# Bias table in four quarters ahead of the transposes, logits in four parts, and the experts' bookkeeping moved within the first heads

## What was changed

The constant masks are laid out in four quarters of 32 partitions with 576 columns each, the embedding is loaded four times (once for each quarter of the partitions, each row twice side by side), and each quarter's product runs on its own 32 x 32 part of the array. Two such groups, of 512 and of 64 columns, stand ahead of the first transpose; two copies and four stores replace five copies and two stores. The logits are four tasks of four token tiles each, and the values' tasks of the front begin one or two maxima earlier. `choose` moves from the end of the front to behind block 0 of the first chunk. `owners` joins `places` behind block 4, with the tile numbers copied into PSUM beforehand. The maxima of the second chunk are spread otherwise over the first chunk's blocks.

```diff
-IDENT, TRI, RANK, THR, TILES = GW, GW + P, GW + 2 * P, GW + 2 * P + E, GW + 2 * P + E + T
+QUARTERS = P // NB
+GQ = GW // QUARTERS
+IDENT, TRI, RANK, THR, TILES = GQ, GQ + P, GQ + 2 * P, GQ + 2 * P + E, GQ + 2 * P + E + T
-FIRST_MAXES = (2, 2, 2, 2, 2, 3, 3)
+FIRST_MAXES = (2, 1, 3, 3, 2, 3, 2)
-FRONT = [(QRY, 0, 0), (KEY, 0, 0), (KEY, 1, 2), (KEY, 2, 4), (KEY, 3, 6), (QRY, 1, 8), (VAL, 0, 10),
-         (VAL, 1, 12), (LOGITS, 0, 13), (VAL, 2, 14), (VAL, 3, 15)]
+FRONT = [(QRY, 0, 0, 0), (KEY, 0, 0, 1), (KEY, 1, 2, 2), (KEY, 2, 4, 3), (KEY, 3, 6, 0), (QRY, 1, 8, 1), (VAL, 0, 9, 2),
+         (VAL, 1, 10, 3), (LOGITS, 0, 11, 0), (VAL, 2, 12, 1), (LOGITS, 1, 13, 0), (VAL, 3, 14, 2), (LOGITS, 2, 15, 0),
+         (LOGITS, 3, 16, 0)]
...
-            sp.dma_start(masks[:, :], consts[0:NB, 0:GW]).then_inc(consts_in, 16)
-            sp.dma_start(relb[:, :], rel_emb).then_inc(consts_in, 16)
+            sp.dma_start(masks[:, :], consts[:, 0:GQ]).then_inc(consts_in, 16)
+            for r in range(QUARTERS):
+                sp.dma_start(relb[NB * r:NB * (r + 1), :, :],
+                             rel_emb.unsqueeze(1).to_broadcast([NB, NB // H, H])).then_inc(consts_in, 16)
             load_x(ARRIVAL[1])
...
-            sp.wait_ge(g_copied, 3)
-            sp.dma_start(g_dram[:, 0:WE], g_max).then_inc(g_out, 16)
-            sp.wait_ge(g_copied, 5)
-            sp.dma_start(g_dram[:, WE:GW], g_near).then_inc(g_near_out, 16)
-            sp.wait_ge(g_out, 16)
+            sp.wait_ge(g_copied, 2)
+            for r in range(QUARTERS):
+                sp.dma_start(g_dram[:, GQ * r:GQ * (r + 1)], g_sb[NB * r:NB * r + H, :]).then_inc(g_out, 16)
+            sp.wait_ge(g_out, 16 * QUARTERS)
...
-                pe.matmul(mb[0:H, n % 2, 0:width], relb[:, :], masks[:, a:a + width],
-                          start=True, stop=True).then_inc(g_ready, 1)
+                for r in range(QUARTERS):
+                    own = slice(NB * r, NB * (r + 1))
+                    mm = pe.matmul(bank[own, 0:b - a], relb[own, :, :].rearrange("p n h -> p (n h)"), masks[own, a:b],
+                                   start=True, stop=True, tile_position=(NB * r, NB * r))
+                mm.then_inc(g_ready, 1)
...
-                for t in range(T):
+                for t in range(TC * m, TC * (m + 1)):
                     mm = pe.matmul(bank[:, t * E:(t + 1) * E], xnT[:, t * P:(t + 1) * P], rw[:, :], start=True, stop=True)
...
+            pe.wait_ge(consts_in, 16 * (1 + QUARTERS))
+            table(0, QB, mb[:, 0, :])
+            table(QB, GQ, mb[:, 1, :])
             pe.wait_ge(ident_in, 16)
             turned(0)
-            pe.wait_ge(consts_in, 32)
-            for n in range(3):
-                table(n)
             turned(1)
             pe.wait_ge(w_in[0], 48)
             front_task(0)
-            table(3)
-            table(4)
             turned(2)
             front_task(1)
             turned(3)
...
             def expert_tiles():
...
+                dve.tensor_copy(pb[:, (T + 1) * E:(T + 1) * E + MT], tnum[:, :]).then_inc(numbers_set, 1)
...
                 dve.tensor_copy(slot_u[:, :], slotf).then_inc(slots_done, 1)
+                numbers = pb[:, (T + 1) * E:(T + 1) * E + MT]
+                dve.tensor_tensor(before_j[:, :, :], numbers.unsqueeze(2).to_broadcast([P, MT, E]),
+                                  ntiles[0][:, PADS:].unsqueeze(1).to_broadcast([P, MT, E]), ALU.is_ge).then_inc(route, 1)
+                dve.wait_ge(route, 9)
                 dve.wait_ge(slots_done, 1)
-                dve.memset(not_read[:, 2:3], 0.0).then_inc(pb_done, 1)
-            def owners():
-                dve.tensor_tensor(before_j[:, :, :], ntiles[0][:, PADS:].unsqueeze(1).to_broadcast([P, MT, E]),
-                                  tnum[:, :].unsqueeze(2).to_broadcast([P, MT, E]), ALU.is_le).then_inc(route, 1)
-                dve.wait_ge(route, 9)
-                dve.tensor_reduce(owner[:, :], before_j[:, :, :], AX.X, ALU.add).then_inc(route, 1)
-                dve.wait_ge(route, 10)
+                dve.tensor_reduce(owner[:, :], before_j[:, :, :], AX.X, ALU.add).then_inc(pb_done, 1)
+                dve.wait_ge(pb_done, PREFIX_DONE)
                 dve.tensor_scalar(owner_i[:, :], owner[:, :], float(E - 1), None, ALU.min).then_inc(owners_done, 1)
...
             chunk_maxima(0, 0, MAXES, 1)
-            choose()
...
-                        if first and (c, b) == (0, 4):
+                        if first and (c, b) == (0, 0):
+                            choose()
+                        elif first and (c, b) == (0, 4):
                             places()
-                        elif first and (c, b) == (0, 6):
-                            owners()
                         elif first and (c, b) == (0, 7):
                             gates()
```

More of the change, by code:

```diff
@@ L183, with had_bank @@
 ARRIVAL = (0, 3, 2, 1)
-FRONT = [(QRY, 0, 0), (KEY, 0, 0), (KEY, 1, 2), (KEY, 2, 4), (KEY, 3, 6), (QRY, 1, 8), (VAL, 0, 10),
-         (VAL, 1, 12), (LOGITS, 0, 13), (VAL, 2, 14), (VAL, 3, 15)]
-FRONT_BANKS = 4
+FRONT = [(QRY, 0, 0, 0), (KEY, 0, 0, 1), (KEY, 1, 2, 2), (KEY, 2, 4, 3), (KEY, 3, 6, 0), (QRY, 1, 8, 1), (VAL, 0, 9, 2),
+         (VAL, 1, 10, 3), (LOGITS, 0, 11, 0), (VAL, 2, 12, 1), (LOGITS, 1, 13, 0), (VAL, 3, 14, 2), (LOGITS, 2, 15, 0),
+         (LOGITS, 3, 16, 0)]
+FRONT_LOGITS = max(k for k, task in enumerate(FRONT) if task[0] == LOGITS)
+def had_bank(k):
+    before = [n for n in range(k) if FRONT[n][3] == FRONT[k][3]]
+    return before[-1] if before else None
 def front_lows(k):
-    return sum(1 for kind, _, _ in FRONT[:k] if kind in (KEY, QRY))
+    return sum(1 for kind, _, _, _ in FRONT[:k] if kind in (KEY, QRY))
 def front_copies(k):
-    return sum(1 for kind, _, _ in FRONT[:k] if kind == VAL)
+    return sum(1 for kind, _, _, _ in FRONT[:k] if kind == VAL)
 def build(nc, x, wq, wk, wv, wo, rel_emb, router_w, w1, b1, w2, b2, consts, out):
@@ L213, in build @@
         ident = sb("ident", [P, P])
-        relb = sb("relb", [NB, H])
+        relb = sb("relb", [P, NB // H, H])
         wide = sb("wide", [P, max(2 * S, MT * P)])
@@ L235, in build @@
         e_max = [max_tables[:, h * TE:(h + 1) * TE] for h in range(2)]
-        masks = max_tables[0:NB, 0:GW]
+        masks = max_tables[:, 0:GQ]
         e_near = sb("e_near", [P, 2, 2, TN])
@@ L252, in build @@
         pool_mark = sb("pool_mark", [P, 1])
[L254 to L257, removed]
+        g_sb = p_sum[1][:, :, :].rearrange("p v n -> p (v n)")[:, 0:GQ]
         rw = sb("rw", [P, E])
@@ L314, in build @@
         g_out = sem("g_out")
-        g_near_out = sem("g_near_out")
         w_in = [sem(f"w_in{p}") for p in range(2)]
@@ L343, in build @@
         base_done = sem("base_done")
+        numbers_set = sem("numbers_set")
         gate_done = sem("gate_done")
@@ L364, in front_bank @@
         def front_bank(k):
-            return front_banks[k % FRONT_BANKS]
+            return front_banks[FRONT[k][3]]
         def max_bank(n):
@@ L428, in _ @@
             sp.dma_start(tnum[:, :], consts[:, TILES:TILES + MT]).then_inc(late_in, 16)
-            sp.wait_ge(g_copied, 3)
-            sp.dma_start(g_dram[:, 0:WE], g_max).then_inc(g_out, 16)
-            sp.wait_ge(g_copied, 5)
-            sp.dma_start(g_dram[:, WE:GW], g_near).then_inc(g_near_out, 16)
-            sp.wait_ge(g_out, 16)
+            sp.wait_ge(g_copied, 2)
+            for r in range(QUARTERS):
+                sp.dma_start(g_dram[:, GQ * r:GQ * (r + 1)], g_sb[NB * r:NB * r + H, :]).then_inc(g_out, 16)
+            sp.wait_ge(g_out, 16 * QUARTERS)
             load_emax(0)
-            sp.wait_ge(g_near_out, 16)
             load_enear(0)
@@ L593, in _, with table @@
         def _(pe):
[L594 to L599, removed]
-                pe.matmul(mb[0:H, n % 2, 0:width], relb[:, :], masks[:, a:a + width],
-                          start=True, stop=True).then_inc(g_ready, 1)
+            def table(a, b, bank):
+                for r in range(QUARTERS):
[3 more added lines that the diff above has]
+                mm.then_inc(g_ready, 1)
             def turned(j):
@@ L681, in project_out, with choices @@
                 return mm
-            def choices(bank):
-                for t in range(T):
+            def choices(bank, m):
+                for t in range(TC * m, TC * (m + 1)):
                     mm = pe.matmul(bank[:, t * E:(t + 1) * E], xnT[:, t * P:(t + 1) * P], rw[:, :], start=True, stop=True)
@@ L696, in front_task @@
             def front_task(k):
[L697 to L703, removed]
+                kind, m, _, _ = FRONT[k]
+                had = had_bank(k)
+                if had is not None:
+                    if FRONT[had][0] in (KEY, QRY):
+                        pe.wait_ge(front_done, front_lows(had + 1))
+                    elif FRONT[had][0] == VAL:
+                        pe.wait_ge(front_copied, front_copies(had + 1))
                 bank = front_bank(k)
```

(35 more changed lines are left out.)

## What the kernel has to compute

```python
xn = layernorm(x)                                  # (2048, 128)
q, k, v = heads(xn @ Wq), heads(xn @ Wk), heads(xn @ Wv)
scores = q @ k.T + rel_emb[bucket(j - i)]          # 32 buckets, 16 heads, no scaling
att = (softmax(scores) @ v) @ Wo
logits = xn @ router_w                             # 14 experts
e = argmax(logits); weight = softmax(logits)[e]
ffn = (gelu(xn @ w1[e] + b1[e]) @ w2[e] + b2[e]) * weight
out = x + att + ffn
```

## Where the time went without the edit

| what | value |
| --- | --- |
| median of 3 runs | 1512.23 us (1508.74 to 1516.58) |
| the profiled execution's own time | 1510.4 us |
| its span | 1508.6 us |
| TensorE busy | 1431.5 us (95%) |
| VectorE busy | 927.9 us (62%) |
| GpSimd busy | 1180.3 us (78%) |
| end of the last reversed copy in the front | 25.50 us from the start |
| first scores matmul | 53.38 us from the start |
| first scores matmul of the second chunk | 102.19 us from the start |

### One profiled run, no edit

How to read it: one execution, slowest core, us unless ns; L and a number is a source line. 1 busy time by engine, 2 the same in 40 slices (tenths; PEclk the granted TensorE clock), 3 DMA queues, 4 the chain that set the end, 5 groups by cost and what they waited for, 6 DMA issues and landing times.

```text
span 1508.6 us, 29011 instructions
## 1 busy us (share of the span) xinstructions
PE 1431.5 (95%) x10495; PEld 813.6 (54%) x10496; DVE 927.9 (62%) x1952; ACT 682.6 (45%) x1010; POOL 1180.3 (78%) x542
## 2 busy tenths in 40 slices
PE   6889999999999999999999999999999999998992
PEld 1545555555555555555555555555555555554781
DVE  6776666766676756766677656766676666750111
ACT  2445445544554445454455445454545454443330
POOL 0479999888888888888888888888888888888004
PEclk9999999999999999999999999999999999999555
DMA  6000110001000000001000100000000200010342
GB/s 160 2 3 15 39 31 3 8 2 53 2 8 1 33 23 3 7 1 54 1 8 1 49 8 3 7 25 30 1 3 1 93 12 1 1 29 1 91 122 68
DMA packets 41803, 37.80 MB, mean 25 GB/s; under 512 B 7010, under 2 KB 38114, under 8 KB 41635
## 3 DMA queue, kind: packets, MB, share of 16 engines
q1 hardware_dynamic: 40642, 33.87, 7.5%
q0 software_dynamic: 1024, 2.10, 0.5%
HBM read 29.91 MB, written 6.05 MB: 24 GB/s over the span
## 4 chain that ended last, share of the span: by engine, by line
PE 86%; DVE 6%; issue 5%; POOL 2%; DMA 1%; ACT 0%; ACTq 0%; POOLq 0%; SPq 0%; DVEq 0%
PE sc L647 29%; PE ob L653 27%; PE mb L630 11%; PE pb L614 4%; DVE mx L1126 4%; PE pb L662 2%; PE pb L670 2%; PE pb L623 2%; PE sc L863 2%; PE pb L638 1%; PE pb L679 1%; PE ob L875 1%; PE pb L875 1%; POOL xs L581 1%; POOL p_sum L559 1%
## 5 line engine op out<-in xcount | busy, mean ns | idle before, releaser
L559 POOL TENSOR_TENSOR p_sum<-p_sum,probs 128x1024 f32<-128x1024 f32 x448 | 1066.0, 2379 | 119.7 <-ACT probs L958 56.6
L1126 DVE TENSOR_REDUCE mx<-mb 128x2 f32<-128x1024 f32 x331 | 404.6, 1222 | 202.6 <-PE mb L630 202.5
L653 PE MATMUL ob<-probs,v_sb 128*64 128x512 f32 x2048 | 489.3, 599 | 0.0
L960 ACT ACTIVATE probs<-sc 128x1024 f32<-128x1024 f32 x256 | 248.6, 1023 | 360.7 <-PE sc L647 203.8
L1131 DVE CUSTOM_DVE_ANT_0 mb<-mb,max_tables_sb 128x512 f32<-128x512 f32 x346 | 232.7, 710 | 154.2 <-issue 154.1
L957 ACT ACTIVATE probs<-sc,e_near 128x512 f32<-128x512 f32 x256 | 176.3, 689 | 303.7 <-PE sc L647 193.5
L630 PE MATMUL mb<-k_hi,q_hi 64*128 64x512 f32 x1008 | 230.0, 451 | 23.7 <-DVE mx L1126 17.4
L653 PEld LDWEIGHTS ob<-probs,v_sb 128*64 128x64 f32 x2048 | 134.8, 137 | 199.5 <-issue 189.1
L630 PEld LDWEIGHTS mb<-k_hi,q_hi 64*128 64x128 f32 x1008 | 94.7, 184 | 252.6 <-issue 154.6
L647 PE MATMUL sc<-q_hi,k_hi 64*128 64x512 f32 x1024 | 204.1, 394 | 1.0 <-ACT m_row L913 0.9
L647 PE MATMUL sc<-q_lo,k_hi 64*128 64x512 f32 x1024 | 202.4, 391 | 0.0
(11 more groups left out here) (125 smaller groups left out, 937.2 us busy)
## 6 DMA issues: line engine op xcount, KB each, us to landing
max_tables_sb<-bias_by_distance SPq DMA_DIRECT2D x16, 576.0 KB, 4.3
w_sb<-in_L_ffn_w SPq DMA_DIRECT2D x58, 128.0 KB, 2.1
e_near<-bias_by_distance SPq DMA_DIRECT2D x16, 384.0 KB, 4.3
sorted_tokens<-zeros SPq DMA_DIRECT2D x1, 1856.0 KB, 12.9
sorted_outputs<-xs SPq DMA_DIRECT2D x7, 256.0 KB, 2.5
y<-in_L_attn_hidden_states SPq DMA_DIRECT2D x4, 256.0 KB, 3.8
out<-y SPq DMA_DIRECT2D x1, 1024.0 KB, 5.1
wqkv<-in_L_attn_Wk SPq DMA_DIRECT2D x8, 64.0 KB, 1.9
```

Of the source, the lines that this page charges most:

```text
L559: pool.tensor_tensor(s[:, :, :], s[:, :, :], ring(r)[:, :, :], ALU.add).then_inc(p_summed, 1)
L653: mm = pe.matmul(ob[rows(h), :], v_sb[vpar][:, u, rows(h)], ring(T * c + u)[:, h, :], start=(u == 0), stop=(u == T - 1), tile_position=(0, ...
L960: act.activation(p[:, :, :], s[:, :, :], ACT.Exp).then_inc(exp_done, 1)
L1126: dve.tensor_reduce(mx[c % 2][:, :, at, b], bank[:, :, :], AX.X, ALU.max).then_inc(mb_done, 1)
```

## Timing with the edit

The kernel now needs 0.58% less time.

| | before | after |
| --- | --- | --- |
| median | 1513.41 us (11 runs) | 1504.36 us (11 runs) |
| lowest to highest | 1507.77 to 1517.55 us | 1502.11 to 1506.71 us |
| profiled execution, its span | 1510.4 us, 1508.6 us | 1506.71 us, 1504.9 us |

The ratio of after to before is 0.9942, with a 95% interval of 0.9926 to 0.9958: the change took 9.05 us off the median, 0.6%. The time lies in the predicted range of 1495 to 1508 us; the predicted gain was 11 to 12 us.

What follows compares the result with a forecast made beforehand. TensorE was taken to bound the kernel almost everywhere (busy 95%), the change acting on the first 100 us. Minus 4.5 (table), 2.2 (logits) and about 5 (first chunk) made minus 11 to 12: 1501 us, range 1495 to 1508.

Steps and rivals of the forecast that it cites:

- the bookkeeping: First query chunk: moving the experts' choice and owners nets about minus 5 us, from less waiting and slow matmuls against new delays.
- The table: First stage: bias product in four quarters at once, about 1.9 us, ahead of the transposes; last reversed copy near 21 us, minus 4.5.
- The three more embedding loads: First stage: 0.41 us of issue each plus gaps push back VectorE's chain, which then bounds the stage, by about 1.35 us.
- the old durations: First stage: replaying the new order with them puts the last reversed copy's end near 21 us instead of 25.5.
- The logits: Front: four parts of 0.94 us each fit between VectorE's maxima, ending its 2.41 us of starving: minus 2.2 us.
- the next two, with three maxima each instead of two: First query chunk: two more blocks with three maxima cost plus 1 us.
- with slots and owners, block 5: First query chunk: slots and owners now delay a maximum in block 5, plus 1.5 us.
- the old place of the comparison and its wait: First query chunk: owner comparison falls from 2.64 to 0.6 us; TensorE's 3.34 us idle there goes, minus 3.3 us.
- the once slow value products, to the second chunk: First query chunk: eight value matmuls took 3.68 us instead of 1.94, a fallen clock likely; slow stretch goes, minus 2.5.
- its way to a slower time: Quarters run serially, block 5's wait slows TensorE, front matmuls run slow: near 1520 us; slower given 0.05.
- the placing of the choice of the expert: First query chunk: choosing experts after block 0 changes little, as the wait there is for the single maxima buffer.
- Kept to the end: Whole kernel: the gain of 11 to 12 us lasts to the end, as the rest is bound by TensorE.

## Review

### Why the prediction was right in size, in part by luck, and wrong in one part

**The main cause.** The gain comes from the front: the bias table's product left the path and the logits no longer block VectorE. With these two alone the kernel took 1501.68 us against 1513.78 (ratio 0.9929, 0.9912 to 0.9946); with the experts' bookkeeping alone it took 1511.98 us (0.9988, 0.9960 to 1.0017); the whole change gives 0.9942 (0.9926 to 0.9958).

That the time of the whole lies in the predicted range is in part luck: two errors of opposite sign met. The front's two parts were forecast at minus 6.7 us and alone gave a ratio of 0.9929, which is 10.7; the bookkeeping was forecast at minus 5 and gave nothing.

**The table, forecast at minus 4.5 us: right mechanism, too small.** The product of the embedding and the masks had stood between the transposes for 4.44 and 3.59 us. With the table alone moved, the kernel was at 0.9957 of the time before, 6.5 us by this ratio and 7.7 between the medians, and in the changed kernel the last reversed copy ended 6.54 us earlier. Two terms of the forecast were mis-sized. The three more embedding loads were to push VectorE's chain back by 1.35 us; its second statistics began at 6.50 us instead of 5.98, only 0.52 us later, since the tokens, issued 1.42 us later (3.65 us against 2.23), landed 2.82 us after their issue instead of 3.73. And the old durations were kept for all of TensorE's work, while the last four transposes and the key projection before them took 0.65 and 1.51 us instead of 0.70 and 1.98. Why they were faster is not shown: the granted clock reads 1.00 over both stretches (15 to 19 us, and 20 to 25 us before). The two terms make up 1.4 of the 2.0 us that were missing; the rest was not traced. The quarters do run side by side: their 16 matmuls took 2.14 us. Ten matmuls, eight of 512 columns and two of 256, had taken 8.03 us, which is 0.89 us for each 512; in turn, the eight of 512 among the 16 would have taken some 7.1 us, an estimate from these lengths. The Trainium skill, "TensorEngine Tiling (Array Packing)", Key Properties, says that different tiles of the array work in parallel; the trace agrees, with these 2.14 us.

**The logits, forecast at minus 2.2 us: right against the profile of before, small against the median.** VectorE's 2.41 us of waiting for the one piece vanished, and 2.31 us were won in the profile between the last copy and the end of the front. But with the table moved and the logits left in one piece, the wait was 3.15 us, and splitting them was worth 4.4 us in the medians (1506.10 to 1501.68). In that execution the granted clock was 1.00 from 30 to 38 us and 0.52 from 38 to 45; it fell while the 32 matmuls with 14 columns each ran, which took 4.20 us. The same came in the piece when the bookkeeping alone was moved (its logits took 5.02 us), and not in the profiled execution of before, where they took 3.74. So how much of the 4.4 us is VectorE's wait and how much is the clock stays open.

**What the forecast did not have: the clock at the start of the first chunk.** In the changed kernel the granted clock was 0.61 from 44 to 48 us, where the chunk begins, against 1.00 from 53 to 57 us at the same place before. That took back 1.34 of the 8.85 us won by the end of the front. The same work, 3.90 us before, took 5.23 to 5.96 us in all four other kernels too, also with the bookkeeping alone moved and the old front. So the fall is not shown to come from the shorter front, and the one profiled execution of before may be the exception; why the clock fell is open.

**The bookkeeping, forecast at minus 5 us: this step failed.** This is the small VectorE work that gives tokens their experts and places, between the maxima of the first chunk. The forecast read a comparison of 2.64 us (for `owners`) and a TensorE wait of 3.34 us, and took both away, at 1.5 us of new delay in block 5, where the work now stands. What the runs showed: nothing was gained. From the start of the first chunk to that of the second it took 48.62 us before, 49.78 with the front alone changed, and 50.23 in the whole change. A chunk has eight blocks. Counted from the start of one block's value products to the next, with the forecast's terms laid on the stretches where they belong:

| stretch of the first chunk | before | after | change | forecast |
| --- | --- | --- | --- | --- |
| to the first value products (slow clock; a maximum fewer) | 7.57 | 8.43 | +0.86 | none |
| the next two, with three maxima each instead of two | 10.66 | 14.53 | +3.87 | +1 |
| the next | 4.36 | 4.35 | -0.01 | none |
| with slots and owners, block 5 | 7.19 | 10.58 | +3.39 | +1.5 |
| the next, a maximum fewer | 5.89 | 4.31 | -1.58 | -1.5 |
| the old place of the comparison and its wait | 9.34 | 6.16 | -3.18 | -3.3 |
| the once slow value products, to the second chunk | 3.61 | 1.87 | -1.74 | -2.5 |

So what was to go went, 6.5 us of the 7.3 forecast, and what came in its place was put at 2.5 us and measured 8.1, with the clock at the start in it. The other three things that ate the gain:

- The wait moved with the work. The comparison, reading PSUM, fell to 0.57 us as hoped (0.6 forecast), but the small operation behind it, from SBUF to SBUF on 29 elements, rose from 0.18 to 1.72 us and ended within 0.03 us of GpSimd's running sum; the 0.18 us had been measured with GpSimd idle. Reading its input from PSUM instead, it took 0.19 us in the midst of such a sum. So VectorE was held by GpSimd, and the change took one operation out of this and left another in. Not every operation in SBUF is held: the reduction between the two, from SBUF to SBUF, took its 0.58 us under the same sum. The Trainium skill, "GPSIMD Engine Reference", Key points, says that GpSimd shares its SBUF interfaces with VectorE and contends with instructions in a 2-port mode or with two SBUF inputs; the trace agrees, with 2.64 and 0.57 us for one comparison, and 1.72 and 0.19 us for the other operation, though no run shows that this one runs in a 2-port mode.
- The forecast gave block 5 a delay of 1.5 us on top of a wait of 0.72 us. It became a wait of 3.47 us, as long as the one removed, and the clock fell behind this one too (granted 0.72 from 77 to 83 us). The forecast named this fall only as its way to a slower time.
- Blocks 2 and 3, with three maxima in one buffer, made TensorE wait four times, about 0.58 us each: 2.3 us of waits alone, where 1 us was forecast for all.

That the placing of the choice of the expert changes little was forecast and holds: the wait for the maxima buffer in block 0 was 1.32 us before and 1.33 after.

**"Kept to the end".** In the profiled executions it was not: 7.24 us at the second chunk's start, 6.99 behind the first turn of the loop over the middle pairs of heads, 4.43 behind the second, 3.7 at the end. With the front's two parts alone it was 7.58 at the second chunk's start, 9.16 and 9.71 behind the turns and 10.5 at the end, so that some 3 us of that gain came later. The medians lie further from before, by 9.05 and 12.1 us, than these single executions do. The rest of the program is the same in all three. What differs lies at the turns of the loop, where TensorE stands without a recorded cause (2.70 and 1.18 us at the first two turns before, 2.74 and 2.49 with the whole change, 1.13 and 2.40 with the front's two parts alone), and where the granted clock fell in some executions and not in others. With the whole change, the windows around the first two turns are

```profile
545.00:575.00 30.00, 27.26 (x184) 14.76 (x184) 15.67 (x47) 13.81 (x22) 20.30 (x9) 0.89 0.02 3
575.00:885.00 310.00, 307.34 (x2370) 171.54 (x2366) 209.55 (x414) 148.61 (x211) 267.81 (x113) 1.00 0.05 16
885.00:910.00 25.00, 22.51 (x159) 12.41 (x158) 13.09 (x41) 12.35 (x22) 17.07 (x8) 0.93 0.02 4
```

and with the front's two parts alone

```profile
545.00:575.00 30.00, 28.87 (x224) 16.14 (x222) 17.82 (x47) 16.12 (x26) 24.51 (x11) 1.00 0.01 3
575.00:885.00 310.00, 304.88 (x2340) 169.42 (x2336) 208.06 (x413) 147.68 (x209) 267.80 (x113) 1.00 0.05 16
885.00:910.00 25.00, 25.00 (x196) 13.80 (x196) 15.41 (x44) 13.70 (x23) 18.75 (x8) 1.00 0.01 1
```

The clock column is 0.89 and 0.93 against 1.00 and 1.00, and 1.00 between the turns in both. Before, it was 0.94 and 1.00. The times of the kernel before lie in two groups by themselves, 5 of 31 from 1504.80 to 1507.84 us and 26 from 1510.46 to 1517.40. One execution of each kernel was profiled, so whether a kernel's front decides how its loop turns fall, or chance does, stays open, and with it whether the moved bookkeeping costs the 2.7 us between the two medians or nothing.

### What to carry to other kernels

When an operation is slow because another engine holds it, moving it, or changing its operands alone, can hand the wait to another operation that needs the same thing: change the operands of the whole chain (here, through PSUM), and look at where the other engine stands at the new place. Small products for which the inputs are there early belong into the time in which the engine waits for its first real work, and a long piece of narrow matmuls between two steps of a tight alternation should be cut to the length of one step. A stall that is removed counts only if no stall of the same length is made elsewhere on the same engine's path: sum up the new place of the work as carefully as the old one.

### What was not expected of the hardware

- A VectorE operation on 29 elements per partition took 1.72 and 1.75 us while GpSimd summed, and 0.18 or 0.19 us with GpSimd idle or with its input in PSUM; the length seen is what was left of GpSimd's sum. A reduction from SBUF to SBUF right before it took 0.58 us under the same sum, as it did without.
- In 32 matmuls of 14 columns in a row, with TensorE busy throughout, the granted clock fell to half in the execution with the table alone moved (0.52 from 38 to 45 us, the piece ran from 35.18 to 39.38) and in that with the bookkeeping alone moved (0.51 from 46 to 53 us, the piece from 43.86 to 48.88), but not before (1.00 from 42 to 53 us). With the same work in four parts between wider matmuls it stayed at 1.00 from 33 to 43 us, and was 0.61 from 44 to 48 us, behind two pauses of TensorE of 1.27 and 0.77 us.
- A wait taken from TensorE in block 5 (3.47 to 2.05 us) gave block 6 a start only 0.43 us earlier, counted from the start of block 5, as the clock fell in both executions, the second time under matmuls that nothing else held up.
